# Row sums, reciprocals and scaled values of a softmax attention core on GpSimd

### What does this kernel compute?

```python
q = src @ in_proj_w[:d].T + in_proj_b[:d]
kv = src @ in_proj_w[d:].T + in_proj_b[d:]
q = q.reshape(B, S, N_HEADS, HEAD_DIM)
kv = kv.reshape(B, S, 2, N_HEADS, HEAD_DIM)
k, v = (kv[:, :, 0], kv[:, :, 1])
scores = jnp.einsum('bthd,bshd->bhts', q, k) * softmax_scale
attention = jax.nn.softmax(scores, axis=-2)
post = jnp.einsum('bhts,bshd->bthd', attention, v)
...
```

### What does the change do?

GpSimd folds the exponentials of head 0 of each tile in ten adds, each over half the elements of the one before, into `zs`. It also makes the reciprocals of all four heads, by a power of -1, and the scaled values. ScalarE accumulates the sums of the other three heads, and waits for the reciprocals of tile t - 2 before it starts tile t. VectorE keeps the maxima alone.

```diff
@@ -1966,6 +1966,7 @@
 
 
 NTERM = 8
+FOLDED = 0
 NHQ = HB // HQ
 
 
@@ -2101,7 +2102,8 @@
     E = sb("E", [P, 3, HQ, T])
     vz = sb("vz", [P, 3, HQ, 32])
     mx, zs, rz = sb("mx", [P, 8]), sb("zs", [P, 8]), sb("rz", [P, 8])
-    s = {n: c.sem("qc_" + n) for n in ("vz0", "filled", "mx", "drained", "rz", "vz", "pv", "post")}
+    fold = sb("fold", [P, T // 2])
+    s = {n: c.sem("qc_" + n) for n in ("vz0", "filled", "mx", "drained", "fold", "rz", "vz", "pv", "post")}
     ps = c.ps
     NTL, NU = B * TPB, B * TPB * HQ
     NTT, NUU = NHQ * NTL, NHQ * NU
@@ -2126,35 +2128,26 @@
         @block.gpsimd
         def _(e):
             e.memset(vz[:, :, :, :], 0.0).then_inc(s["vz0"], 1)
-
-        @block.scalar
-        def _(e):
-            def save(n):
-
-                e.wait_ge(s["pv"], (n + 1) * TPB)
-                e.activation(post[:, n, :], ps[:, 6:8, :].rearrange("p a n -> p (a n)"), ACT.Copy).then_inc(s["post"], 1)
-
-            for u in range(NUU):
-                t, h = u // HQ, u % HQ
-                e.wait_ge(s["mx"], u + 1)
-                if t >= 3 and h == 0:
-                    e.wait_ge(s["pv"], t - 2)
-                e.activation(E[:, t % 3, h, :], slot(u), ACT.Exp, bias=mx[:, u % 8:u % 8 + 1],
-                             accum_out=zs[:, u % 8:u % 8 + 1]).then_inc(s["drained"], 1)
-                if u % (TPB * HQ) == 4 and t >= TPB:
-                    save(t // TPB - 1)
-            save(NHQ * B - 1)
-
-        @block.vector
-        def _(e):
             e.wait_ge(s["vz0"], 1)
+
+            def row_sum(t, h):
+
+                e.wait_ge(s["drained"], HQ * t + h + 1)
+                n = T // 2
+                e.tensor_tensor(fold[:, 0:n], E[:, t % 3, h, 0:n], E[:, t % 3, h, n:T], ALU.add).then_inc(s["fold"], 1)
+                for k in range(1, 10):
+                    n //= 2
+                    e.wait_ge(s["fold"], 10 * t + k)
+                    to = fold[:, 0:n] if n > 1 else zs[:, HQ * (t % 2) + h:HQ * (t % 2) + h + 1]
+                    e.tensor_tensor(to, fold[:, 0:n], fold[:, n:2 * n], ALU.add).then_inc(s["fold"], 1)
 
             def weight(t):
 
                 r = slice(HQ * (t % 2), HQ * (t % 2) + HQ)
                 hq = t // NTL
                 e.wait_ge(s["drained"], HQ * t + HQ)
-                e.reciprocal(rz[:, r], zs[:, r]).then_inc(s["rz"], 1)
+                e.wait_ge(s["fold"], 10 * t + 10)
+                e.tensor_tensor(rz[:, r], zs[:, r], c.neg_one[:, :].broadcast_to([P, HQ]), ALU.pow).then_inc(s["rz"], 1)
                 e.wait_ge(s["rz"], t + 1)
                 if t >= 3:
                     e.wait_ge(s["pv"], t - 2)
@@ -2162,12 +2155,38 @@
                                 v[:, t % NTL, hq * HQ * DH:(hq + 1) * HQ * DH].rearrange("p (h d) -> p h d", d=DH),
                                 rz[:, r].unsqueeze(2).broadcast_to([P, HQ, DH]), ALU.mult).then_inc(s["vz"], 1)
 
+            for t in range(NTT):
+                row_sum(t, FOLDED)
+                weight(t)
+
+        @block.scalar
+        def _(e):
+            def save(n):
+
+                e.wait_ge(s["pv"], (n + 1) * TPB)
+                e.activation(post[:, n, :], ps[:, 6:8, :].rearrange("p a n -> p (a n)"), ACT.Copy).then_inc(s["post"], 1)
+
+            for u in range(NUU):
+                t, h = u // HQ, u % HQ
+                e.wait_ge(s["mx"], u + 1)
+                if t >= 3 and h == 0:
+                    e.wait_ge(s["pv"], t - 2)
+                if t >= 2 and h == 0:
+                    e.wait_ge(s["rz"], t - 1)
+                if h == FOLDED:
+                    e.activation(E[:, t % 3, h, :], slot(u), ACT.Exp, bias=mx[:, u % 8:u % 8 + 1]).then_inc(s["drained"], 1)
+                else:
+                    e.activation(E[:, t % 3, h, :], slot(u), ACT.Exp, bias=mx[:, u % 8:u % 8 + 1],
+                                 accum_out=zs[:, u % 8:u % 8 + 1]).then_inc(s["drained"], 1)
+                if u % (TPB * HQ) == 4 and t >= TPB:
+                    save(t // TPB - 1)
+            save(NHQ * B - 1)
+
+        @block.vector
+        def _(e):
             for u in range(NUU):
                 e.wait_ge(s["filled"], u + 1)
                 e.tensor_reduce(mx[:, u % 8:u % 8 + 1], slot(u), AX, ALU.max, negate=True).then_inc(s["mx"], 1)
-                if u % HQ == 1 and u >= HQ:
-                    weight(u // HQ - 1)
-            weight(NTT - 1)
 
         @block.tensor
         def _(e):
```

More of the change, by code:

```diff
@@ L2128, in _, with weight @@
             e.memset(vz[:, :, :, :], 0.0).then_inc(s["vz0"], 1)
+            e.wait_ge(s["vz0"], 1)
+            def row_sum(t, h):
[7 more added lines that the diff above has]
+                    e.tensor_tensor(to, fold[:, 0:n], fold[:, n:2 * n], ALU.add).then_inc(s["fold"], 1)
+            def weight(t):
+                r = slice(HQ * (t % 2), HQ * (t % 2) + HQ)
+                hq = t // NTL
+                e.wait_ge(s["drained"], HQ * t + HQ)
+                e.wait_ge(s["fold"], 10 * t + 10)
+                e.tensor_tensor(rz[:, r], zs[:, r], c.neg_one[:, :].broadcast_to([P, HQ]), ALU.pow).then_inc(s["rz"], 1)
+                e.wait_ge(s["rz"], t + 1)
+                if t >= 3:
+                    e.wait_ge(s["pv"], t - 2)
+                e.tensor_tensor(vz[:, t % 3, :, 0:DH],
+                                v[:, t % NTL, hq * HQ * DH:(hq + 1) * HQ * DH].rearrange("p (h d) -> p h d", d=DH),
+                                rz[:, r].unsqueeze(2).broadcast_to([P, HQ, DH]), ALU.mult).then_inc(s["vz"], 1)
+            for t in range(NTT):
+                row_sum(t, FOLDED)
+                weight(t)
         @block.scalar
@@ L2149, in _ @@
         def _(e):
[L2150 to L2156, removed]
-                e.reciprocal(rz[:, r], zs[:, r]).then_inc(s["rz"], 1)
-                e.wait_ge(s["rz"], t + 1)
-                if t >= 3:
-                    e.wait_ge(s["pv"], t - 2)
-                e.tensor_tensor(vz[:, t % 3, :, 0:DH],
-                                v[:, t % NTL, hq * HQ * DH:(hq + 1) * HQ * DH].rearrange("p (h d) -> p h d", d=DH),
-                                rz[:, r].unsqueeze(2).broadcast_to([P, HQ, DH]), ALU.mult).then_inc(s["vz"], 1)
             for u in range(NUU):
```

### What did one profiled run look like?

How to read it: one execution, slowest core, us unless ns; L and a number is a source line. 1 busy time by engine, 2 the same in 40 slices (tenths; PEclk the granted TensorE clock), 3 DMA queues, 4 the chain that set the end, 5 groups by cost and what they waited for, 6 DMA issues and landing times. The chain is left out here.

```text
span 2833.3 us, 41395 instructions
## 1 busy us (share of the span) xinstructions
PE 2412.3 (85%) x14309; PEld 1583.6 (56%) x14309; DVE 1938.1 (68%) x5212; ACT 1273.7 (45%) x2205; POOL 532.1 (19%) x471
## 2 busy tenths in 40 slices
PE   4999999999999799978999788888887468888756
PEld 3888888878888544435444466666665241111244
DVE  6666566556656654564545677777777989999678
ACT  3444444444434354422544333333332138999722
POOL 3212212221221200011000244444443000000120
PEclk9999999999999799987999999999999678999988
DMA  1000000000000054410544200000000013000000
GB/s 57 1 2 2 1 2 2 1 2 2 1 2 1 27 141 122 122 42 10 139 121 118 62 20 19 19 19 19 19 19 0 1 47 121 30 30 16 17 1 15
DMA packets 54608, 98.36 MB, mean 35 GB/s; under 512 B 9147, under 2 KB 35571, under 8 KB 48499
## 3 DMA queue, kind: packets, MB, share of 16 engines
q1 hardware_dynamic: 54451, 96.14, 12.8%
HBM read 86.16 MB, written 9.96 MB: 34 GB/s over the span
## 5 line engine op out<-in xcount | busy, mean ns | idle before, releaser
L2167 DVE TENSOR_REDUCE qc_mx<-ps 128x1 f32<-128x1024 f32 x256 | 298.8, 1216 | 19.0 <-PE ps L2183 18.9
L2142 ACT ACTIVATE qc_E<-ps,qc_mx 128x1024 f32<-128x1024 f32 x256 | 285.0, 1115 | 29.2 <-DVE qc_mx L2167 29.1
L1024 DVE TENSOR_TENSOR moe_sg<-moe_sg,moe_us 128x512 f32<-128x512 f32 x192 | 132.2, 692 | 222.9 <-ACT moe_us L1121 222.8
L1117 ACT ACTIVATE moe_sg<-ps 128x512 f32<-128x512 f32 x192 | 114.7, 597 | 195.2 <-PE ps L1073 195.0
L2183 PE MATMUL ps<-qa_qs,qa_ks 64*128 64x512 bf16 x512 | 155.5, 393 | 53.8 <-ACT qc_E L2142 45.0
L1073 PE MATMUL ps<-moe_zT,moe_w 128*128 128x512 f32 x384 | 199.8, 602 | 0.0
L1076 PE MATMUL ps<-moe_zT,moe_w 128*128 128x512 f32 x384 | 198.1, 597 | 0.0
L507 ACT ACTIVATE gdn_XT<-ps 128x512 f32<-128x512 f32 x160 | 95.6, 597 | 220.1 <-PE ps L416 211.4
L1083 PE MATMUL ps<-moe_sg,moe_w 128*128 128x512 f32 x384 | 192.2, 592 | 0.0
L2183 PEld LDWEIGHTS ps<-qa_qs,qa_ks 64*128 64x128 bf16 x512 | 28.0, 95 | 227.3 <-ACT qc_E L2142 211.7
L626 DVE TENSOR_TENSOR gdn_Pm<-ps,const 128x256 f32<-128x256 f32 x128 | 54.4, 425 | 144.3 <-PE ps L388 142.4
(11 more groups left out here) (400 smaller groups left out, 5217.2 us busy)
## 6 DMA issues: line engine op xcount, KB each, us to landing
moe_cb<-moe_rows SPq DMA_DIRECT2D x30, 768.0 KB, 5.8
moe_cb<-moe_rows SPq DMA_DIRECT2D x32, 512.0 KB, 6.5
moe_cb<-moe_rows SPq DMA_DIRECT2D x30, 256.0 KB, 5.7
moe_w<-in_moe_w SPq DMA_DIRECT2D x48, 128.0 KB, 2.0
la_W<-in_la_W SPq DMA_DIRECT2D x16, 256.0 KB, 3.0
qa_qs<-qk_rows SPq DMA_DIRECT2D x8, 512.0 KB, 3.5
qa_ks<-qk_rows SPq DMA_DIRECT2D x8, 512.0 KB, 4.4
moe_w<-in_moe_w SPq DMA_DIRECT2D x48, 64.0 KB, 1.8
```

What stands on the lines that cost most here:

```text
L1024: e.tensor_tensor(sg[:, r, :], sg[:, r, :], us[:, r, :], ALU.mult).then_inc(s["au"], 1)
L2142: e.activation(E[:, t % 3, h, :], slot(u), ACT.Exp, bias=mx[:, u % 8:u % 8 + 1], accum_out=zs[:, u % 8:u % 8 + 1]).then_inc(s["drained"], 1)
L2167: e.tensor_reduce(mx[:, u % 8:u % 8 + 1], slot(u), AX, ALU.max, negate=True).then_inc(s["mx"], 1)
```

### How fast was the old version?

| what | value |
|---|---|
| measured time, median of 3 | 2836.81 us |
| the profiled execution | 2835.11 us, span 2833.3 us |
| TensorE busy | 2412.3 us (85%) |
| VectorE busy | 1938.1 us (68%) |
| ScalarE busy | 1273.7 us (45%) |
| GpSimd busy | 532.1 us (19%) |
| first and last start of the core's reductions (L2167) | 2335.7 and 2663.9 us |
| from 2400 to 2450 us: TensorE, VectorE, ScalarE, GpSimd busy | 42.61, 48.49, 46.94, 0.00 us |

### What did the forecast say?

The prediction took VectorE to bound the attention core before, at 5.14 us a tile, and GpSimd's serial chain after: 64 x (6.35 - 5.14) = 77 us more, to about 2914 us, range 2865 to 2965.

### What happened to the run time?

Slower: a run takes 2.5% more time than it did.

The changed kernel takes 2907.19 us (median of 4 runs, 2906.36 to 2908.36) beside 2836.97 us for the kernel before on the same chip: a ratio of 1.0248, 95% interval 1.0230 to 1.0266, 70.2 us more. The profiled execution took 2906.36 us, span 2904.6 us, 71.3 us over the span of before.

What follows compares the result with a forecast made beforehand.

Steps and rivals of the forecast that it cites:

- GpSimd's chain outgrows the tile and sets the rate: Attention core: ten adds, power and multiply in series on GpSimd take 6.2 to 6.5 us a tile against 5.14, adding 77 us.
- The price of a small add, extrapolated from two sizes: GpSimd's fold: about 2.1 ns an element over a base of about 0.18 us, so ten adds come to 3.95 us.
- The size of a tile's chain: GpSimd, per tile: adds 3.95 us, eleven gaps about 0.9, power 1.03, multiply about 0.25; together about 6.2 to 6.5 us.
- TensorE waits for the scaled values before it starts later scores, so GpSimd sets the rate: Attention core: TensorE's wait for GpSimd's scaled values passes GpSimd's pace to the whole core, 6.35 us a tile against 5.14.
- What VectorE and ScalarE save turns into idle time: Attention core: VectorE's 22.6 us over 64 tiles and ScalarE's one accumulator read in four bring no gain, only idle time.
- The strongest way to the other side, 2815 us, if GpSimd stayed under 4.8 us a tile: Attention core: cheaper small adds let GpSimd hide behind VectorE, whose saved 22 us come through; chance of faster 0.05.

### Why was the prediction right?

The prediction said 2914 us (2865 to 2965), slower with a chance of 0.93; measured were 2907.19 us. Its steps one by one:

**GpSimd's chain outgrows the tile and sets the rate: right, and the main cause of the 70.2 us.** The ten adds, the power and the multiply on GpSimd take 5.30 us, and the gaps between them add 0.88 us: 6.18 us a tile, where the kernel before needs 5.14 us; 63 x 1.04 = 65.6 us. GpSimd had no idle time beyond those gaps. With two of the ten adds left out, so that the sum is only a part, a tile took 5.66 us and the kernel 2870.71 us, 36.5 us less. With five left out (1.47 us less) it took 2823.78 us, and GpSimd waited for ScalarE again.

**The price of a small add, extrapolated from two sizes: right, with a choice that was not argued.** The line through 451 ns at 128 elements and 1270 ns at 512, both read in the kernel before, gave 0.18 us plus 2.1 ns an element, 3.95 us for ten adds. Measured were 4.04 us: 0.19 us at one element, 1275 ns at 512. "GPSIMD Engine Reference" of the Trainium skill, section 3.1, gives about 2.6 cycles an element for such an add, which at its 1.2 GHz is an estimate of 2.17 ns. The trace agrees with (1275 - 726) / 256 = 2.14 ns. The same trace of the kernel before has another add of 128 elements at 904 ns, eight times, which the prediction passed over; a line through it would have come out far above the measured 4.04 us.

**The size of a tile's chain: the term that missed, by little.** The prediction's terms (3.95 us of adds, 0.9 us of gaps, 1.03 and 0.25 us) add up to 6.13 us, yet it took 6.35 us as the middle of a padded 6.2 to 6.5. The measured 6.18 us stand near the sum. The padding was worth 0.17 x 64 = 11 us too much, and the 5.7 us of span ahead of the 63 turns and behind them were left out. That these two errors partly cancel, and leave the prediction only 7 us too high, is luck.

**TensorE waits for the scaled values before it starts later scores, so GpSimd sets the rate: the end is right, the link is not needed.** TensorE's product did wait, 52.8 us for the scaled values. With TensorE's product moved one tile later its wait for GpSimd fell from 52.8 to 6.9 us, and the kernel still took 2904.50 us. An engine with 6.18 us of work in each tile sets the rate through whichever wait comes first; loosening one moves it to the next.

**What VectorE and ScalarE save turns into idle time: right.** VectorE's idle time before its reductions went from 19.0 to 95.8 us while their cost stayed at 1219 ns.

**The strongest way to the other side, 2815 us, if GpSimd stayed under 4.8 us a tile: it hides there, but the gain was put too high.** At 4.7 us a tile, with five adds left out, the kernel took 2823.78 us. A tile took 4.93 us there, the pace of the other engines; how far above 4.7 us GpSimd's work could go was not tested, except that 5.66 us is too much. With only reciprocals and scaled values on GpSimd, and all sums on ScalarE, it took 2824.14 us. So of the 22.6 us taken off VectorE some 13 came through. The 22.6 us are the durations of 63 reciprocals and multiplies, and these overlap with the operations beside them: with both moved away VectorE was busy for 296.3 us of the core instead of 310.6, only 14.3 us less. Its idle time before the reductions hardly changed, 21.5 us beside 19.0. ScalarE's spared reads of one sum in four are worth nothing that these runs show: 2823.78 us without them, 2824.14 us with them.

**What the prediction did not see.** It treated the two halves of the change as parts of one sum. They are not. The fold alone on GpSimd, with VectorE multiplying as before, took 2922.01 us, more than the whole change, though its 4.74 us are less than a tile and GpSimd idled 113.2 us before its first adds. VectorE's multiply of 32 elements then took 920 ns in the mean instead of 192, which is 46.6 us over 64 tiles; another 35.8 us were VectorE's longer waits for TensorE's scores, which were not taken apart. When GpSimd was made to start its fold only after that multiply, the multiply was back at 192 ns and the kernel took 2880.99 us. The whole change avoids this, since it takes VectorE's only operation of the core with two inputs in SBUF away from it. The trace of the kernel before held a hint: its adds of 904 ns all began while VectorE ran an operation with two tensor inputs, those of 451 ns beside one with a single tensor input.

The granted clock of TensorE in the core was 0.83 after and 0.96 before. Nothing here points to it as the cause: GpSimd had no idle time beyond its gaps, and TensorE waited 52.8 us for it.

### What carries over to other kernels?

An idle engine is free only up to the length of a turn. Add up its whole serial chain, each operation at its own size with the gap before it, and hold that against the time of a turn. Here 4.7 us a tile hid behind the 4.93 us of the other engines, and at 5.66 and 6.18 us the time of a tile was that of GpSimd's chain. Six of the ten adds of this halving tree have 32 elements or fewer and take 0.19 to 0.25 us each, most of it the same fixed cost. Five of them are 1.47 us of the fold's 4.74 (gaps counted), and leaving those five out, at the price of a partial sum, made the difference between 70 us slower and 13 us faster. A chain that fits is not enough, though: the fold alone fitted and cost 85 us. So before giving GpSimd long reads of SBUF, look for short VectorE operations with two SBUF inputs on the critical path beside them.

### What did the runs show of the hardware?

- A GpSimd add of 128 partitions took 193 ns at 1 element, 221 at 16, 455 at 128, 726 at 256 and 1275 at 512. An operation that depends on the one before began 0.08 us after it; the power, behind two waits, 0.14 us after the last add (9.2 us over 64).
- A power over four elements took 1017 ns on GpSimd; VectorE's reciprocal of the same four took 167 ns.
- VectorE's multiply with both inputs in SBUF stood for up to 1292 ns until GpSimd's running add was over. Its reciprocal with one input was not held up (163 ns), nor were its reductions out of PSUM (1211 ns).
- A GpSimd add of 128 elements took 451 ns beside VectorE operations with one tensor input, and 904 ns where it began during one with two.
